# Second attention stage of a fused graph network: LayerNorm statistics of three of four columns on ScalarE instead of VectorE

### Which function is being tuned?

```python
def _layernorm(x, axis=-1, eps=1e-05):
    m = jnp.mean(x, axis=axis, keepdims=True)
    v = jnp.var(x, axis=axis, keepdims=True)
    return (x - m) / jnp.sqrt(v + eps)

x = _layernorm(x + _L0_gnn_ref(x, edge_index, edge_weight, ...))
x = _layernorm(x + _L1_gnn_ref(x, ..., edge_attr_3, edge_index))
x = _layernorm(x + _L2_gnn_ref(x, edge_attr_64, src, dst, ...))   # edge softmax over 8 heads, segment sum, bias
x = _layernorm(x + _L3_gnn_ref(x, edge_attr_20, ...))
```

### What does the change do?

In `attention_nodes(2)` alone, `norm_of` gets `own_cols=3`. `ln_stats` and `ln_measure` on VectorE then treat only column 0. For columns 1 to 3 ScalarE runs, once `join` is done, three Identity passes with scale 1/256 whose sum over the row is the mean, a wait on its own semaphore, and three Square passes of (mean - z) whose sum is 256 times the variance. These passes write their elementwise output to `xo`, which `ln_apply` overwrites later. One more Ln of 128x3 elements (scale 1/256) follows, then the Ln of the fourth column and the Exp. The root step also waits for the store that last read this `xo` buffer.

```diff
-        def norm_of(ctx, NS, G, z, y, by_exp=False):
+        def norm_of(ctx, NS, G, z, y, by_exp=False, own_cols=0):
...
+            averaged, squared = stage_of("averaged", NS), stage_of("squared", NS)
+            GD = G - own_cols
 
             def ln_stats(e, i, s, complete):
 
                 hold(e, *done(complete, i, s))
-                for k in range(G):
+                for k in range(GD):
                     ins = e.bn_stats(row_stats[s][:, k, :], z[s][:, k, :])
                 ins.then_inc(signal(folded, s), 1)
 
             def ln_measure(e, i, s):
 
                 hold(e, *done(folded, i, s))
-                for k in range(G):
+                for k in range(GD):
                     ins = e.bn_aggr(mean_var[s][:, k, :], row_stats[s][:, k, :])
                 ins.then_inc(signal(measured, s), 1)
 
             def ln_root(e, i, s):
                 hold(e, *done(measured, i, s))
+                if own_cols:
+                    hold(e, *done(squared, i, s))
+                    e.activation(sd[s][:, GD:G, 0], mean_var[s][:, GD:G, 1], ACT.Ln, bias=epsc[:], scale=1.0 / D)
                 if by_exp:
-                    e.activation(sd[s][:, :, 0], mean_var[s][:, :, 1], ACT.Ln, bias=epsc[:]).then_inc(signal(rooted, s), 1)
+                    e.activation(sd[s][:, 0:GD, 0], mean_var[s][:, 0:GD, 1], ACT.Ln, bias=epsc[:]).then_inc(signal(rooted, s), 1)
...
+            def ln_own(e, i, s, complete):
+                hold(e, *done(complete, i, s))
+                for k in range(GD, G):
+                    ins = e.activation(y[s][:, k, :], z[s][:, k, :], ACT.Identity, scale=1.0 / D, accum_out=mean_var[s][:, k, 0:1])
+                ins.then_inc(signal(averaged, s), 1)
+                hold(e, *done(averaged, i, s))
+                for k in range(GD, G):
+                    ins = e.activation(y[s][:, k, :], z[s][:, k, :], ACT.Square, bias=mean_var[s][:, k, 0:1], scale=-1.0,
+                                       accum_out=mean_var[s][:, k, 1:2])
+                ins.then_inc(signal(squared, s), 1)
...
-                ln_stats, ln_measure, ln_root, ln_invert, ln_shift, ln_apply = norm_of(ctx, NZ, G, z, xo, True)
+                OWN = 3 if layer == 2 else 0
+                ln_stats, ln_measure, ln_root, ln_invert, ln_shift, ln_apply, ln_own = norm_of(ctx, NZ, G, z, xo, True, OWN)
...
                         def root(t):
+                            if OWN:
+                                hold(e, *came(stored, t - NZ))
+                                ln_own(e, *divmod(t, NZ), joined)
                             ln_root(e, *divmod(t, NZ))
                             ln_invert(e, *divmod(t, NZ))
```

More of the change, by code:

```diff
@@ L934, in ln_apply @@
                 ins.then_inc(signal(finished, s), 1)
-            return ln_stats, ln_measure, ln_root, ln_invert, ln_shift, ln_apply
+            return ln_stats, ln_measure, ln_root, ln_invert, ln_shift, ln_apply, ln_own
         def hop_nodes():
@@ L957, in hop_nodes @@
                 steps, started, ones = semaphore("steps"), semaphore("started"), semaphore("ones")
-                ln_stats, ln_measure, ln_root, ln_invert, ln_shift, ln_apply = norm_of(ctx, NS, G, z, xo)
+                ln_stats, ln_measure, ln_root, ln_invert, ln_shift, ln_apply, _ = norm_of(ctx, NS, G, z, xo)
                 def ran(stage, t):
```

### What did one profiled run look like?

The page is one execution under the profiler, slowest core; times in us unless marked ns, Lnnn a source line. Parts: engine busy times, 40 slices in busy tenths (PEclk is TensorE's granted clock), DMA queues, the critical chain, the costliest instruction groups (busy, mean ns, idle before and its releaser), DMA issues. The chain is left out here.

```text
span 6937.2 us, 82611 instructions
## 1 busy us (share of the span) xinstructions
PE 5075.5 (73%) x19558; PEld 3375.8 (49%) x19558; DVE 5495.8 (79%) x15789; ACT 3450.6 (50%) x9241; POOL 3993.9 (58%) x3957
## 2 busy tenths in 40 slices
PE   6940003999996887888886666666999989999444
PEld 3520002777774444444443222223777768888222
DVE  7996766888885787878785999997999966666676
ACT  3613675777774444444442222223555534444788
POOL 5924776777775777777773333332777720000677
PEclk9975556999997778887776555556999999999555
DMA  9958898999995777777774777774888877777899
GB/s 308 406 203 171 289 318 269 315 311 311 313 310 196 250 251 251 255 252 255 252 253 155 230 226 229 231 229 140 136 137 138 137 195 256 256 257 256 278 315 306
DMA packets 962802, 1707.82 MB, mean 246 GB/s; under 512 B 219641, under 2 KB 478445, under 8 KB 962195
## 3 DMA queue, kind: packets, MB, share of 16 engines
q1 hardware_dynamic: 538130, 905.31, 38.8%
q0 software_dynamic: 207808, 479.25, 28.3%
q10 hardware_dynamic: 216384, 317.98, 12.5%
HBM read 860.71 MB, written 892.73 MB: 253 GB/s over the span
## 5 line engine op out<-in xcount | busy, mean ns | idle before, releaser
L1345 POOL DMA_INDIRECT rows<-T,index_i x784 | 745.6, 951 | 712.0 <-DVE sums L1564 496.0
L933 ACT ACTIVATE xo<-z,shift,rsd 128x256 f32<-128x256 f32 x1568 | 828.8, 587 | 356.4 <-DVE shift L927 342.8
L2011 POOL DMA_INDIRECT xt<-X,node_i x392 | 370.8, 946 | 949.5 <-POOLq L2081 825.9
L1384 PE MATMUL psRes<-xt,ident 128*128 128x512 f32 x784 | 732.2, 1034 | 0.0
L1758 POOL DMA_INDIRECT A<-comb,ai x392 | 617.6, 1575 | 182.1 <-ACT comb L1820 119.9
L1402 PE MATMUL psV<-w2s,xT 128*128 128x272 f32 x1568 | 511.6, 485 | 124.6 <-ACT xT L1444 66.1
L899 DVE BATCH_NORM_STATS2 row_stats<-z 128x6 f32<-128x256 f32 x1568 | 570.5, 416 | 6.8
L1402 PEld LDWEIGHTS psV<-w2s,xT 128*128 128x128 f32 x1568 | 354.2, 236 | 267.5 <-ACT xT L1444 94.4
L1351 POOL DMA_INDIRECT rowsd<-T,dst_i x392 | 396.5, 1012 | 119.4 <-issue 118.8
L771 POOL DMA_INDIRECT rows<-XT,src_i x392 | 392.4, 1001 | 121.5 <-issue 108.5
L1012 POOL DMA_INDIRECT xt<-in_x,input_i x392 | 385.3, 983 | 119.5 <-issue 118.9
(11 more groups left out here) (447 smaller groups left out, 13735.7 us busy)
## 6 DMA issues: line engine op xcount, KB each, us to landing
S<-sums SPq DMA_DIRECT2D x196, 544.0 KB, 4.3
A<-wide_zero SPq DMA_DIRECT2D x196, 512.0 KB
S<-sums SPq DMA_DIRECT2D x392, 256.0 KB, 3.8
X<-xo ACTq DMA_DIRECT2D x196, 512.0 KB, 4.1
T<-tt ACTq DMA_DIRECT2D x196, 280.0 KB, 4.7
T<-tt ACTq DMA_DIRECT2D x98, 544.0 KB, 3.8
XT<-in_x SPq DMA_DIRECT2D x1, 50176.0 KB
XE<-xe SPq DMA_DIRECT2D x196, 256.0 KB, 3.5
```

The costliest lines, as they stand in the source:

```text
L933: ins = e.activation(y[s][:, k, :], z[s][:, k, :], ACT.Identity, bias=shift[s][:, k, :], scale=rsd[s][:, k, :])
L1345: e.indirect_dma_start(rows[t % NR][:, k, :], None, table, bass.IndirectOffsetOnAxis(ap=at_i[:, column(t, k)], axis=0))\
L1384: mm = e.matmul(psRes[:, at].rearrange("p (g d) -> p g d", g=2), ident[:], xt[t % NX][:, half * 2:half * 2 + 2, :], start=False, stop=True)
```

### How long did it take before?

| what | value |
|---|---|
| median of 3 runs | 6938.64 us (6932.25 to 6943.95) |
| the profiled execution, its own time | 6938.97 us, span 6937.2 us |
| busy over the whole span | VectorE 79%, TensorE 73%, GpSimd 58%, ScalarE 50% |
| second attention stage, first and last `score` (line 1530, 98 times) | starts at 3789.7 and 4751.0 us |
| in that stage, 4200 to 4400 us | VectorE busy 190.96 us of 200, TensorE 133.48, GpSimd 75.58, ScalarE 56.71; granted TensorE clock 0.53; DMA 0.71 |
| a read of VectorE's accumulator in the following stage (line 1842) | 83 ns mean |

### What was predicted before the run?

VectorE was taken to bound the stage before, the loop through ScalarE after: 6.61 + 4.1 = 10.7 us a slot, 0.65 us longer, about 64 us lost over 98 slots, giving 7002 us, range 6945 to 7065.

### Faster or slower?

Slower: a run takes 0.62% more time than it did.

The changed kernel takes 6980.43 us (median of 4 runs, 6977.53 to 6984.14) against 6937.11 us for the kernel before (4 runs): a ratio of 1.0062, 95% interval 1.0045 to 1.0079. It is 43 us slower. Its profiled execution has a span of 6977.6 us.

The account below looks back on a forecast made before the run.

Parts of the forecast that it names:

- VectorE bounds the stage before: Second attention stage, kernel before: VectorE is the limit, busy 190.96 us of a 200 us window, 10.05 us a slot.
- What the change takes off VectorE: Each slot of the second attention stage: three of four statistics and aggregates leave VectorE, 1.06 + 0.27 = about 1.3 us.
- The slot by VectorE's work alone: Second attention stage: if VectorE stayed the limit, a slot would take about 8.75 us.
- The loop through ScalarE: Shift to next shift: 6.61 us of VectorE work plus 4.1 us of ScalarE chain make a 10.7 us slot.
- the accumulator read: After each of six ScalarE passes: a separate read instruction would add 0.1 us (pipelined) to 0.2 us (drained).
- The three Identity passes: ScalarE's chain between join and shift: three Identity passes, repeating every 0.32 us, take 1.04 us without reads.
- the Squares: ScalarE's chain between join and shift: three Square passes, repeating every 0.41 us, take 1.31 us without reads.
- two Ln and the Exp: ScalarE's chain between join and shift: these three instructions take 0.75 us.
- the four handovers: Chain between join and shift: handovers take 0.15 us.
- the loss a slot: Second attention stage: each slot becomes 0.65 us longer, about 64 us over 98 slots.
- VectorE waits about 2 us before each shift: Second attention stage after the change: VectorE idles about 2 us before each shift, spending its saved time there.
- Clock, DMA and GpSimd are not limiting: Second attention stage: none of these three sets its time; no size given.

### Why was the prediction right, and which terms were off?

**The main cause.** The change took about 1.1 us of work a slot off VectorE, but put a serial chain on ScalarE between two VectorE steps of the same slot, the join and the shift. The chain is three passes for the sums, three for the squares, two Ln and an Exp. The stretch between join and shift grew from 3.44 to 3.86 us, the slot from 10.05 to 10.41 us, and VectorE, done with its other work after 2.43 us, stood still for 1.43 us a slot. With the same ScalarE passes, but the shift one iteration later and the exponentials one iteration earlier, both out of this loop, the kernel took 6842.1 us, 1.4% less than before; with the loop left and VectorE's statistics put back as well, it took 6978.8 us, like the changed kernel (6980.4). So it is the loop that sets the time, and not VectorE's own work. ScalarE's work counts by its length inside the loop: with two columns moved instead of three the kernel took 6889.2 us, less than before.

**VectorE bounds the stage before.** Right: it is busy 190.96 of 200 us. With one column on ScalarE it is still so (190.62 us busy), and the kernel gains 35 us against the runs beside it (6903.5 against 6938.3 us).

**What the change takes off VectorE: predicted 1.3 us a slot, shown about 1.1.** The prediction took three quarters of the 1.41 us of four statistics and of the 0.38 us of four aggregates. But one statistic alone takes 0.43 us and one aggregate 0.18, not a quarter. In a row of four they overlap: each statistic lasted 414 ns on average, and the four together 1.41 us. From the join's end to the next `score`, 1.77 us became 0.60, 1.17 less; of that about 0.07 us come back, as `score` and `combine` take 1.83 us instead of 1.76. In the kernel before they began and ended with these two instructions, behind a join that ended at 4206.47:

```profile
4208.24 0.16 DVE L1530 TENSOR_TENSOR dot<-rows,all_t 128x32 f32<-128x32 f32 x1
...
4209.79 0.21 DVE L1570 TENSOR_SCALAR small<-sums 128x32 f32<-128x32 f32 x1
```

The slot by VectorE's work alone was forecast as 8.75 us. With the waits moved the stage is 101.6 us shorter, 1.04 a slot, so that slot is about 9.0 us (10.05 less 1.04).

**The loop through ScalarE: predicted 6.61 + 4.1 = 10.7 us, measured 6.55 + 3.86 = 10.41.** The first term is VectorE's work from the shift to the end of the next join, the second ScalarE's chain from there to the next shift. The form of the sum was right. The term that was sized too large is the accumulator read. After each pass ScalarE reads the accumulated sum, indeed by an instruction of its own, 0.19 us long, but it overlaps with its neighbours: Identity passes repeat every 0.40 us, where 0.32 was reckoned without a read, and Square passes every 0.49, where it was 0.41. That is 0.08 to 0.09 us a read; the prediction put it at 0.1 to 0.2 us, without a row behind these bounds, and took about the middle. (The 0.41 us are two passes in 0.91 us less one pass, which lasts 0.50 us on average in the trace before.) The three Identity passes with their reads took 1.31 us (forecast without reads 1.04), the Squares 1.58 (1.31), two Ln and the Exp 0.71 (0.75), the four handovers 0.26 (0.15). Thus 10.41 and not 10.7 us: the loss a slot is 0.36 us where 0.65 was forecast. The time came out at 6980 us, 22 us under the 7002 that were forecast, and slower, as forecast. Some luck brought the two closer. About 34 us of the loss come from the repeated slots; another 5 us arose in the last three, where VectorE has nothing to fill its wait, and the prediction did not reckon with these.

The Trainium skill (ScalarE: Activation LUTs, section "What ACT_TABLE_LOAD costs") gives an ACTIVATE with immediate operands 186 ns + 0.833 ns per element, about 93 ns more for each pointer operand, and an overlap of about 93 ns back to back. An estimate from these figures for 256 elements is 399 ns with immediates and 492 ns with one pointer. The trace agrees: the passes of this change average 405 ns (Identity) and 498 ns (Square, with a pointer for the mean), and in the kernel before two passes of 0.50 us take 0.91 us together, an overlap of 0.09 us.

**VectorE waits about 2 us before each shift.** Too much: 1.43 us. The forecast 0.65 us a slot of loss plus 1.3 of saving gave 1.95; both terms were too large, and their errors add here.

**"Clock, DMA and GpSimd are not limiting".** Right: with the waits moved, the stage ran 1.04 us a slot faster at a granted clock of 0.55 and a DMA share of 0.79.

**What the prediction did not see.** It named the shift as the place where VectorE waits. There is a second one right behind: the add needs exponentials, which ScalarE issues after the root step although their input is ready earlier. With only the shift freed the kernel took 6963.1 us, still 0.3% slower than before, with 1.11 us of idle time before the add. This changed nothing in the sum, because the shift comes first, but a repair by the shift alone fails.

### What carries over to other kernels?

Before work moves from a full engine to an idle one, lay the receiving engine's chain beside the time that the giving engine can fill until it needs the result: here 2.43 us of filling against 3.86 us of chain, and VectorE waits for the difference, 1.43 us, in every slot. The change loses if this wait is longer than the work it saved, about 1.1 us here. If the chain is longer, move less (two of four columns: 6889 us), or consume the result one iteration later and let everything that doesn't depend on the chain go ahead of it on the receiving engine (all three columns: 6842 us). Here the second paid only once both waits of VectorE on the chain were moved (6963 us with one of them).

### What did the runs show of the hardware?

A ScalarE pass with an accumulated sum is two instructions in the trace, ACTIVATE and ACTIVATION_READ_ACCUMULATOR. The read lasts 186 to 187 ns on average, yet adds only 80 to 90 ns to the distance between passes: Square passes start 0.49 us apart, where passes with one pointer and no sum start 0.41 us apart; Identity passes start 0.40 us apart, against an estimate of 0.32 without the read. An Ln over 128x1 elements takes 0.28 us and one over 128x3 takes 0.30, as the one over 128x4 did. Splitting that one into two lengthened the stretch from the first Ln's start to the Exp's end from 0.54 to 0.71 us, by 0.17 us, for no element more.
